# Second layer's input: one of two multiply-adds per tile is divided between ACT and POOL

**Profile.** How to read it: one execution, slowest core, us unless ns; L and a number is a source line. 1 busy time by engine, 2 the same in 40 slices (tenths; PEclk the granted TensorE clock), 3 DMA queues, 4 the chain that set the end, 5 groups by cost and what they waited for, 6 DMA issues and landing times.

```text
span 899.6 us, 14947 instructions
## 1 busy us (share of the span) xinstructions
PE 747.5 (83%) x5100; PEld 465.5 (52%) x5100; DVE 494.3 (55%) x1477; ACT 193.1 (21%) x358; POOL 205.1 (23%) x259
## 2 busy tenths in 40 slices
PE   2388989889976999997199994699999999798964
PEld 1255556555555784456055552478555455555431
DVE  6298988879876206977223332980223021531978
ACT  6022221111114101322001000340333121342113
POOL 3001000000003401421235552370000000110797
PEclk9999999999978999985589998799999999789788
DMA  9899998999995000312527778740600000400003
GB/s 225 320 365 371 356 358 327 344 345 389 368 334 132 1 1 0 115 46 69 178 85 246 247 252 238 198 188 1 280 1 0 1 0 1 190 1 0 1 0 114
DMA packets 32478, 150.46 MB, mean 167 GB/s; under 512 B 4322, under 2 KB 4572, under 8 KB 21139
## 3 DMA queue, kind: packets, MB, share of 16 engines
q1 hardware_dynamic: 28083, 135.33, 43.4%
q0 software_dynamic: 4320, 14.16, 4.2%
HBM read 135.25 MB, written 14.23 MB: 166 GB/s over the span
## 4 chain that ended last, share of the span: by engine, by line
PE 63%; DMA 15%; DVE 13%; issue 3%; POOL 3%; ACT 2%; SPq 0%; POOLq 0%; DVEq 0%; ACTq 0%
PE psum L1349 16%; DMA X<-in_edge_attr 12%; PE psum L1470 8%; PE psum L1400 7%; PE psum L1608 5%; PE psum L1619 5%; DVE late L1297 4%; PE psum L1664 4%; PE psum L1389 4%; PE psum L1560 4%; PE psum L1405 2%; DVE ln_st L920 2%; PE psum L1598 1%; DVE X L1241 1%; POOL ln_rs L646 1%
## 5 line engine op out<-in xcount | busy, mean ns | idle before, releaser
L1400 PE MATMUL psum<-X 128*32 128x128 f32 x1728 | 62.8, 289 | 42.0 <-DMA X<-in_edge_attr 30.1
L646 POOL TENSOR_TENSOR ln_rs<-ln_ve,small 125x1 f32<-125x1 f32 x60 | 45.3, 755 | 204.8 <-DVE ln_ve L924 202.8
L989 DVE TENSOR_SCALAR spare<-U,X 128x200 bf16<-128x200 f32 x328 | 83.4, 317 | 0.0
L1470 PE MATMUL psum<-AT,hi 125*128 125x500 f32 (+1 forms) x240 | 56.5, 371 | 32.1 <-ACT hi L769 31.1
L1400 PEld LDWEIGHTS psum<-X 128*32 128x32 f32 x1728 | 47.6, 115 | 63.2 <-DMA X<-in_edge_attr 37.9
L1349 PE MATMUL psum<-HT,W 128*128 128x417 f32 (+1 forms) x192 | 67.3, 512 | 0.0
L761 ACT ACTIVATE X<-psum 128x128 f32<-128x128 f32 x81 | 22.4, 277 | 198.2 <-PE psum L1400 198.2
L1470 PEld LDWEIGHTS psum<-AT,hi 125*128 125x128 f32 x240 | 41.4, 198 | 41.7 <-ACT hi L769 26.9
L1349 PE MATMUL psum<-HT,late 128*128 128x417 f32 (+1 forms) x144 | 58.0, 559 | 3.0 <-DVE late L1297 2.0
L984 DVE TENSOR_TENSOR spare<-U 128x500 bf16<-128x500 f32 x82 | 55.6, 678 | 0.3 <-issue 0.3
L1470 PE MATMUL psum<-AT,lo 125*128 125x500 f32 (+1 forms) x240 | 54.8, 365 | 0.2 <-DVE lo L1052 0.2
(11 more groups left out here) (255 smaller groups left out, 1285.5 us busy)
## 6 DMA issues: line engine op xcount, KB each, us to landing
X<-in_edge_attr SPq DMA_DIRECT2D x54, 1024.0 KB, 6.6
spare<-in_edge_attr SPq DMA_DIRECT2D x27, 1024.0 KB, 6.6
W<-in_moe_w SPq DMA_DIRECT2D x10, 512.0 KB, 7.4
picked_rows<-H SPq DMA_DIRECT2D x10, 448.0 KB
W<-in_w SPq DMA_DIRECT2D x2, 2048.0 KB, 11.0
late<-in_tv_w SPq DMA_DIRECT2D x1, 4096.0 KB, 14.1
W<-in_tv_w SPq DMA_DIRECT2D x1, 4096.0 KB, 12.8
U<-expert_rows SPq DMA_DIRECT2D x9, 448.0 KB
```

The costliest lines, as they stand in the source:

```text
L646: pl.tensor_tensor(o, v, minus_half[0:v.shape[0], :], ALU.pow).then_inc(inv_std_ready, 1)
L989: nc.vector.tensor_scalar(key_hot[s][:, j, :], iota_key, keys[s][:, j:j + 1], None, ALU.is_equal)
L1400: mm = nc.tensor.matmul(psum[s][HOT * f:HOT * (f + 1), 0:P], dst_hot[s][:, j, :], edge_rows[s][:, j * D + f * P:j * D + (f + 1) * P], star ...
L1470: mm = nc.tensor.matmul(b[:, 0:w], part[0:TP, n % (2 * GROUP), f * P:(f + 1) * P], AT3[:, s, c:c + w], start=opens, stop=False, skip_group ...
```

**Old kernel.**

- median of 3 runs: 893.12 us (891.59 to 900.85)
- profiled execution, its own time: 901.4 us
- its span: 899.6 us
- busy: PE, DVE, POOL, ACT: 747.5, 494.3, 205.1, 193.1 us
- granted TensorE clock, mean: 0.91
- 563 to 592 us of the span: busy PE, DVE, ACT, POOL: 19.55, 27.50, 9.78, 9.07 us

**Computes.**

```python
# first layer's feed-forward: two of eight experts for each node
expert_weights, expert_indices = top_k(softmax(x_flat @ router_w.T), 2)
expert_weights = expert_weights / (expert_weights.sum(-1, keepdims=True) + 1e-09)
out_sel = take_along_axis(out_all, expert_indices[:, :, None], axis=1)
x = x + (out_sel * expert_weights[:, :, None]).sum(axis=1)
# second layer's graph network
n = layernorm(x)
agg = segment_sum(n[src], dst, num_segments=1250)
h = (1.0 + eps) * n + agg            # then h @ W1, batch norm, relu, h @ W2, ...
```

**Change tried.** ACT multiplies the first expert's rows by their weight, in place; POOL adds them to X; DVE's one remaining multiply-add adds the second expert's rows. ACT scales tiles 0 to 2 ahead of its loop, and tile t + 2 behind the normalization of tile t. POOL issues the add of tile t ahead of the inverse deviation and shift of tile t - 1. The weights get a semaphore of their own.

```diff
 # POOL
-            for t in range(TILES):
-                scale_and_shift("x2", t)
+            for t in range(TILES + 1):
+                if t < TILES:
+                    pl.wait_ge(first_scaled, t + 1)
+                    pl.tensor_tensor(X[:, t, :], X[:, t, :], back[t][:, 0, :], ALU.add).then_inc(first_added, 1)
+                if t >= 1:
+                    scale_and_shift("x2", t - 1)
 # ACT
+            def scale_first(t):
+
+                ac.wait_ge(gathered[t], 32)
+                nc.scalar.activation(back[t][:, 0, :], back[t][:, 0, :], ACT.Copy, scale=rw[:, 0, t:t + 1]).then_inc(first_scaled, 1)
+
+            ac.wait_ge(gates_ready, 2)
+            for t in range(3):
+                scale_first(t)
             for k in range(TILES + 5):
                 for t in (0, 1) if k == 0 else (k + 1,):
                     if t < TILES:
                         normalized(2, t, X[:, t, :], h2_ready)
+                    if 3 <= t + 2 < TILES:
+                        scale_first(t + 2)
                 if k < TILES:
                     ac.wait_ge(h2_ready, k + 1)
                 split_half(1, k)
 # DVE
             for k in range(2):
-                did(nc.vector.tensor_tensor(rw[:, k, :], top_v[:, :, k], rtmp, ALU.mult))
-            settle()
+                nc.vector.tensor_tensor(rw[:, k, :], top_v[:, :, k], rtmp, ALU.mult).then_inc(gates_ready, 1)
+            ve.wait_ge(gates_ready, 2)
 
             for t in range(TILES + 1):
                 if t < TILES:
-                    ve.wait_ge(gathered[t], 32)
-                    for k in range(2):
-                        chain(nc.vector.scalar_tensor_tensor(out=X[:, t, :], in0=back[t][:, k, :], scalar=rw[:, k, t:t + 1], in1=X[:, t, :],
-                                                             op0=ALU.mult, op1=ALU.add))
+                    ve.wait_ge(first_added, t + 1)
+                    chain(nc.vector.scalar_tensor_tensor(out=X[:, t, :], in0=back[t][:, 1, :], scalar=rw[:, 1, t:t + 1], in1=X[:, t, :],
+                                                         op0=ALU.mult, op1=ALU.add))
                     layer_norm_stats(X[:, t, :], t, negated=True)
```

More of the change, by code:

```diff
@@ L353, in gnn_ffn_kernel @@
         gelu_done, beta_added = sem("gelu_done"), sem("beta_added")
+        gates_ready, first_scaled, first_added = sem("gates_ready"), sem("first_scaled"), sem("first_added")
         side_full, side_copied = sem("side_full"), sem("side_copied")
```

**Effect.** Change in run time: +1.0%.

The median went from 892.86 us (891.59 to 900.85) to 905.88 us (903.58 to 911.77), four runs each. The measured ratio is 1.0103, 95% interval 1.0057 to 1.0149: slower, by 5 to 13 us (the quotient of these two medians alone is 1.0146). The profiled execution took 906.26 us with a span of 904.5 us (before: 901.4 and 899.6).

A forecast was written before the change was run, and what follows sets the result against it. The prediction took DVE to bound the kernel where the change acts, with a closed loop through ACT and POOL replacing its pace: 893.1 + 7.4 (loop) + 2 (start-up) = 902.5 us, range 898 to 907.

The forecast's parts named there:

- the loop: From tile 3 on, normalize, scale, add, inverse deviation, shift: about 4.2 us a tile in place of 2.97, six tiles costing 7.4 us.
- DVE sets the pace before: From 563 to 592 us DVE bounds the kernel, 2.97 us a tile; the change takes about 0.76 us a tile from it.
- The start-up: Tile 0 goes through ACT and POOL, 0.8 + 1.39 us, before a multiply-add shorter by 0.76; first loop fills: about 2 us.
- The tail behind the last tile: What follows the last tile up to the kernel's end was claimed to stay, adding nothing to the sum.
- The feared opposite: Scalings run ahead, POOL's 2.4 us a tile sets the pace, ending near 891.5 us; any time within 1% got 0.40.

**Why the prediction was right.**

It foretold a kernel slower by about 9 us, at 902.5 us, because scaling and add close a loop over two in-order queues. The kernel took 905.88 us, ratio 1.0103 (1.0057 to 1.0149), and the loop is the main cause: a new tile came every 3.81 us in place of 2.97. Point by point:

- **DVE sets the pace before, 2.97 us a tile, and was to be relieved of about 0.76 us a tile.** In the stretch in which the ten tiles are summed its busy time fell from 27.64 to 26.42 us only. The multiply-add of 0.75 us is gone from each tile, but the low part of the split, 0.43 us where no add ran beside it, now runs beside POOL's add and takes 1.23. The Trainium skill's page "SBUF — State Buffer", under "Who interferes with whom", says that a VectorE instruction with two SBUF inputs contends with a GpSimd instruction that reads SBUF. The trace agrees: both operands of that split and of the add lie in SBUF, the split starts 0.33 us behind the add, takes 1.23 us in place of 0.43, and ends 0.28 us behind the add (590.89 against 590.61 us).
- **The loop is the main cause.** In ACT's queue the scaling of tile t stood behind the normalization of tile t-2; that waited for POOL's shift of tile t-2; and POOL's next instruction, the add of tile t, waited for the scaling. From tile 3 on the adds came 3.81 us apart where the kernel before had a tile every 2.97 us, and each engine sat idle for the other: ACT 2.08 us and POOL 1.54 us per tile. With the scalings moved one tile further ahead, the same work ended at the time of before (ratio 0.9998, 0.9958 to 1.0038), and the stage, from the first load of expert rows to the last tile's inverse deviation, fell from 39.76 to 34.40 us (33.40 before). With each scaling of tiles 3 to 9 made twice, the spacing rose from 3.81 to 4.43 us, by the whole 0.62 us from one scaling's start to the next one's. With the add on DVE and the scalings left in their place, the spacing was 2.97 us again.
- **The loop was forecast at 4.05 to 4.5 us, and measured 3.81.** This term was mis-sized. A POOL add was put at 1.39 us, its duration in another place, and the next operation followed 1.25 us after its start; a scaling took 0.70 and not 0.8; and the inverse deviation 0.73, near the low end of the 0.66 to 1.01 that was assumed. The 1.01 was read as its time beside a multiply-add, but in the kernel before the 0.66 of 586.04 us runs beside one too, from 586.21 us on. The 1.01 of 565.68 us began 0.17 us behind its multiply-adds, not ahead of them:

```profile
565.51 1.53 DVE L1241 SCALAR_TENSOR_TENSOR X<-U,W,X 125x512 f32<-125x512 f32 x2
```

In the changed kernel the inverse deviation begins 0.24 us ahead of the multiply-add (590.58 against 590.82 us), and so resembles the short one.

- **The start-up was forecast at about 2 us.** By the starts of the inverse deviations after the first load, the changed kernel is 1.46 us late at tile 0, 2.89 at tile 3 (18.43 against 15.54 us) and 7.08 at tile 8 (37.50 against 30.42). The inverse deviation of tile 2 is the first behind an add of the loop; up to its start 2.26 us were lost (14.61 against 12.35), about as forecast. The six tiles from there to tile 8 lost the other 4.82 us, where 7.4 were forecast.
- **The tail behind the last tile was taken to stay, and it did.** The last tile's inverse deviation waits for no scaling, which gives back 0.72 us of the 7.08; this was not in the forecast. From there to the end both take the same time, 307.85 against 307.6 us.
- **The terms were too large, and that the time still came near is in part luck.** They gave 9.4 us for the stage, and the trace has 6.36 (2.26 + 4.82 - 0.72); yet the time came out 3.4 us above the forecast and not below it. The medians, 892.86 and 905.88 us, are 13 us apart, and the interval of the ratio reaches from 5 to 13: the kernel before alone scattered from 889.42 to 903.23 us in 25 later runs, and over five traces the first load of the stage started between 552.37 and 558.60 us. Against the median of those 25 runs, 899.99 us, the changed kernel is 5.9 us longer, though the two were not run side by side. So the runs bear out the sign and the cause; of the size, the trace's 6.4 us is the better figure, and what the medians show beyond it was not traced to anything in the change.

The feared opposite, scalings that run ahead so that POOL's own 2.4 us a tile sets the pace and the kernel comes out slightly faster, did not come even where they ran ahead. With the scalings one tile further ahead the adds averaged 3.13 us apart: every other multiply-add on DVE fell beside POOL's add and took 1.76 us in place of 0.74, and POOL then waited 1.82 us for the statistics. So once the loop was open, DVE and POOL held each other up, and part of DVE's relief went there (DVE was busy for 23.65 us of that stage, 27.64 before the change). That this alone kept the adds from 2.4 us was read from the trace; no run tested it.

**What to carry to other kernels.**

When work moves from a full engine to idle ones, write down the order of each queue and follow one tile through them: an operation that feeds an engine, issued behind one that waits for that same engine's last result, makes a loop whose length is the sum of its steps, however idle the engines are. The profile shows it as two engines that both idle each turn and release each other. Issuing the feeding operation one tile earlier opens the loop; then look whether the engines that now work side by side hold each other up.

**What was not expected of the hardware.**

A DVE multiply-add on two SBUF tiles of 125x512 took 0.74 to 0.75 us with no add beside it and 1.76 to 1.78 us when it started about 0.25 us behind POOL's add of the same shape. Those adds took 1.46 to 1.48 us in place of 1.27; each of them had begun 0.13 us behind a split on DVE that was still running (566.38 against 566.25 us in the kernel with the scalings further ahead), and that split took 0.45 us, hardly more than 0.43. In the changed kernel, where the split started 0.33 us behind the add, it was the other way round: 1.23 us for the split and 1.28 for the add. These rows fit an order in which the operation that starts first keeps its time and the later one becomes longer; which of the two DVE operations beside it lengthened the add of 1.46 us, no run separates. DVE's statistics of one SBUF tile, 0.69 to 0.70 us, showed no such cost beside an add (564.37 us in the kernel with the scalings further ahead, with POOL's add from 564.34 on).
